# Selective scan: the skip term on TensorE, finished sums and part of the C split on ScalarE, one activation table set

**Profiler page.** One profiled execution on the slowest core, in us unless ns is written; L12 is line 12 of the kernel. 1 busy time (PEld: TensorE's weight loads), 2 busy tenths in 40 slices (PEclk: granted clock), 3 DMA queues, 4 the chain that ended last, 5 costly groups with the idle time before them and its releaser, 6 DMA issues. The chain is left out here.

```text
span 1927.0 us, 24366 instructions
## 1 busy us (share of the span) xinstructions
PE 1704.9 (88%) x7730; PEld 1038.8 (54%) x7730; DVE 1494.8 (78%) x2746; ACT 826.9 (43%) x1384; POOL 688.5 (36%) x419
## 2 busy tenths in 40 slices
PE   7888979777999995997788888888989999999997
PEld 2232323223677774885233333334768778788786
DVE  7999999999866666731788898884876776776677
ACT  5657464443414554321367777776521111111112
POOL 5898989996065544201130000000031320330100
PEclk8999989999999997998699999999989999999999
DMA  5344342331059996744443333320010000000002
GB/s 146 102 123 129 96 134 87 100 86 54 7 190 389 415 413 228 265 187 173 114 118 93 94 94 93 88 77 3 1 66 1 34 34 1 33 33 1 1 1 88
DMA packets 110702, 211.63 MB, mean 110 GB/s; under 512 B 18907, under 2 KB 35675, under 8 KB 109681
## 3 DMA queue, kind: packets, MB, share of 16 engines
q1 hardware_dynamic: 105457, 193.30, 30.5%
q0 software_dynamic: 5120, 16.78, 2.6%
HBM read 144.95 MB, written 62.65 MB: 108 GB/s over the span
## 5 line engine op out<-in xcount | busy, mean ns | idle before, releaser
L2022 DVE TENSOR_REDUCE att_top<-att_first 128x1 f32<-128x512 f32 x512 | 332.1, 686 | 70.3 <-PE att_first L1902 62.9
L561 DVE TENSOR_TENSOR_SCAN ssm_h<-ssm_da,ssm_dbx 128x512 f32<-128x512 f32 x256 | 304.6, 1207 | 6.4 <-ACT ssm_da L424 6.1
L294 POOL TENSOR_TENSOR ssm_dbx<-ssm_u,ssm_bbc 128x2048 f32<-128x2048 f32 x63 | 285.5, 4533 | 34.0 <-DVE ssm_h L561 30.8
L1984 ACT ACTIVATE att_prob<-att_second 128x1024 f32<-128x1024 f32 x256 | 248.1, 1022 | 87.5 <-PE att_second L1922 82.3
L651 PE MATMUL ssm_y<-ssm_hc,all_ident 128*128 128x512 f32 x396 | 224.3, 651 | 68.7 <-DVE ssm_hc L510 63.1
L424 ACT ACTIVATE ssm_da<-ssm_dt,ssm_minus_a 128x512 f32<-128x512 f32 x256 | 176.8, 691 | 188.7 <-DVE ssm_h L561 188.5
L2412 ACT ACTIVATE ffn_silu<-ffn_pg 128x256 f32<-128x256 f32 x112 | 43.2, 386 | 406.5 <-PE ffn_pg L129 406.5
L2277 POOL TENSOR_TENSOR pairs_raw<-pairs_raw,pairs_scales 128x512 f32<-128x512 f32 x42 | 42.3, 1042 | 489.7 <-DMA pairs_raw<-in_w 489.7
L1902 PE MATMUL att_first<-att_ks,att_qs 48*128 48x512 f32 x512 | 133.4, 510 | 65.2 <-DVE att_top L2022 50.5
L127 PE MATMUL ffn_pg<-pairs_wh,last_XH 128*128 128x512 f32 x448 | 176.7, 394 | 1.7 <-PEq L2080 1.7
L128 PE MATMUL ffn_pg<-pairs_wl,last_XH 128*128 128x512 f32 x448 | 176.5, 394 | 0.0
(11 more groups left out here) (335 smaller groups left out, 3570.2 us busy)
## 6 DMA issues: line engine op xcount, KB each, us to landing
all_X<-in_w SPq DMA_DIRECT2D x29, 769.0 KB, 10.2
ssm_bbc<-brow_dram SPq DMA_DIRECT2D x64, 256.0 KB, 4.1
ssm_cbs<-crow_dram SPq DMA_DIRECT2D x58, 256.0 KB, 3.5
att_qs<-qk_dram SPq DMA_DIRECT2D x192, 64.0 KB, 2.2
att_ks<-qk_dram SPq DMA_DIRECT2D x192, 64.0 KB, 2.2
sorted_x<-ssm_zero SPq DMA_DIRECT2D x47, 256.0 KB, 3.6
sorted_y<-exp_y SPq DMA_DIRECT2D x47, 256.0 KB, 10.5
mlps_raw<-in_w SPq DMA_DIRECT2D x14, 769.0 KB, 9.8
```

The costliest lines, as they stand in the source:

```text
L294: nc.gpsimd.tensor_tensor(dbx[:, n % 2], u[:, n // STATE % 2], bbc[:, n % RING, :].unsqueeze(1).to_broadcast([P, KC, NB]), ALU.mult).then_ ...
L561: nc.vector.tensor_tensor_scan(h[:, n % 2, c, :], da[:, i % 2, :], dbx[:, n % 2, c, :], 0.0, ALU.mult, ALU.add).then_inc(h_ready, 1)
L1984: nc.scalar.activation(prob[step % 2][:, js, :], p_second[second_place(step, pair) % 2][:], ACT.Exp, scale=DK ** -0.5).then_inc(exp_done, 1)
L2022: nc.vector.tensor_reduce(top[w % 2][:, qt, item:item + 1], p_first[first_place(m) % FIRSTS][:], AX.X, ALU.max).then_inc(max_done, 1)
```

**Old kernel.**

- median of 3 runs: 1930.8 us (1930.02 to 1931.08)
- span of the profiled execution: 1927.0 us
- first scan instruction starts: 32.67 us
- window 207 to 272 us: DVE busy 64.07 of 65.00, POOL 60.88, PE 54.30, ACT 35.07
- window 272 to 322 us: DVE busy 47.92 of 50.00, POOL 45.60, PE 40.79, ACT 28.43
- ACT table loads up to 420 us at Ln and at the `da` Exp: 4 and 4, 1283 ns each

**Reference program.**

```python
A = -jnp.exp(A_log)                                  # 512 channels x 16 states
xp = jnp.einsum('bld,rd->blr', x, x_proj_w)          # x: 4 x 512 x 512
dt_in, B, C = xp[..., :16], xp[..., 16:32], xp[..., 32:]
dt = jax.nn.softplus(jnp.einsum('blr,dr->bld', dt_in, dt_proj_w) + dt_proj_b)
dA = jnp.exp(dt[..., None] * A)
dBx = dt[..., None] * B[:, :, None, :] * x[..., None]
# over time: h = dA_t * h + dBx_t;  y = sum over the states of h * C_t
y = jnp.moveaxis(ys, 0, 1) + D * x
x = _layernorm(x + y)                                # so x enters as (D + 1) x
```

**Patch.** A table set that holds Exp and Ln is loaded once ahead. ACT makes four diagonal matrices of `D + 1`, TensorE adds their products with `x` into `y` during states 6, 9, 12 and 13 of each batch, and ACT copies the finished `y` over `x`. ACT also rounds C's rows of batches 1 to 3 (`high_c`), does batch 0's Relu, and takes the logarithm by chunk. GpSimd makes two of batch 0's four products `u = dt x`, and batch 0's chunks are finished in the order 1, 2, 3, 0. The diff without its semaphore declarations:

```diff
         RING = 4
         STEPS = BATCH * STATE
         LAST = KC - 1
+        AFTER_FIRST = (*range(1, KC), 0)
         SUMMED = (7, 8, 10, 11)
+        DIRECT = (6, 9, 12, 13)
         wx = sb("wx", [P, KC, ROWS])
         wdt = sb("wdt", [RANK, DIM])
         dtb = sb("dtb", [P, KC])
         alog = sb("alog", [P, KC, STATE])
         minus_a = sb("minus_a", [P, KC, STATE])
         d1 = sb("d1", [P, KC])
+        skip = sb("skip", [P, KC, P])
         zero = sb("zero", [P, DIM])
         rows = sb("rows", [ROWS, 2, NB])
         c_parts = sb("c_parts", [P, BATCH, NB], F32R)
...
 
             def masked_ln(b, c):
                 pool.wait_ge(mask_ready, made(b, c))
-                pool.wait_ge(ln_ready, b + 1)
+                pool.wait_ge(ln_ready, KC * b + c + 1)
                 nc.gpsimd.tensor_tensor(ln[:, c, :], ln[:, c, :], dt[:, b % 2, c, :], ALU.mult).then_inc(masked, 1)
 
             def scaled_x(b, c):
...
             def first_inputs():
 
                 pool.wait_ge(b_in[0], 16)
-                pool.wait_ge(u0_ready, KC)
+                pool.wait_ge(x_in[0], 16)
                 for c in range(1, KC):
+                    if c < LAST:
+                        pool.wait_ge(dt0_ready, AFTER_FIRST.index(c) + 1)
+                        nc.gpsimd.tensor_tensor(u[:, 0, c, :], dt[:, 0, c, :], g.XT[:, c, 0:NB], ALU.mult).then_inc(u0_pool, 1)
+                        pool.wait_ge(u0_pool, c)
+                    else:
+                        pool.wait_ge(u0_ready, 1)
                     mul = nc.gpsimd.tensor_tensor(dbx[:, 0, c, :], u[:, 0, c, :], bbc[:, 0, :], ALU.mult)
                     mul.then_inc(dbx0_ready if c < LAST else dbx_ready, 1)
+                pool.wait_ge(u0_ready, 2)
 
             def inputs(n):
                 pool.wait_ge(b_in[n % RING], 16 * (n // RING + 1))
...
 
         @block.scalar
         def _(act):
+            nc.scalar.preload_act_table_set("natural_log_exp_and_others")
             act.wait_ge(loaded, 112)
             nc.scalar.activation(minus_a[:], alog[:], ACT.Exp).then_inc(a_ready, 1)
+
+            def diagonal(c):
+                act.wait_ge(d1_ready, 1)
+                act.wait_ge(consts, 4)
+                nc.scalar.activation(skip[:, c, :], g.ident[:], ACT.Copy, scale=d1[:, c:c + 1]).then_inc(skip_ready, 1)
+
+            def high_c(b):
+                act.wait_ge(consts, 3)
+                nc.scalar.activation(c_parts[AT_C, b, :], aux[AT_C, :], ACT.Copy).then_inc(c_hi_ready, 1)
+
+            def finished(b, c):
+                if c < LAST:
+
+                    act.wait_ge(y_own, by_dve(STATE * (b + 1) - 1) + c + 1)
+                else:
+                    act.wait_ge(y_pool, by_pool(STATE * (b + 1)))
+                if b:
+                    act.wait_ge(u_ready, made(b, LAST))
+                else:
+                    act.wait_ge(u0_ready, 2)
+                    act.wait_ge(u0_pool, 2)
+                nc.scalar.activation(g.XT[:, c, b * NB:(b + 1) * NB], y[:, c, :], ACT.Copy).then_inc(y_read, 1)
 
             def copy_rows(b):
                 act.wait_ge(rows_ready, b + 1)
...
                 if b == 2:
 
                     act.wait_ge(low0_ready, c + 1)
-                    act.wait_ge(ln_ready, 1)
+                    act.wait_ge(ln_ready, KC)
                 if b > 2:
                     act.wait_ge(dt_summed, made(b - 2, c))
                 nc.scalar.activation(mag[:, b % 2, c, :], z_of(b, c), ACT.Abs, bias=dtb[:, c:c + 1]).then_inc(mag_ready, 1)
...
                     act.wait_ge(part0_ready, c + 1)
                 if b > 2:
                     act.wait_ge(dt_summed, made(b - 2, c))
-                nc.scalar.activation(pos[:, b % 2, c, :], z_of(b, c), ACT.Relu, bias=dtb[:, c:c + 1]).then_inc(pos_ready, 1)
+                nc.scalar.activation(pos[:, b % 2, c, :], z_of(b, c), ACT.Relu,
+                                     bias=dtb[:, c:c + 1]).then_inc(pos_ready if b else pos0_ready, 1)
 
             def exponential(b, c):
                 act.wait_ge(mag_ready, KC * b + c + 1)
...
                 act.wait_ge(e_ready, KC * b + c + 1)
                 if b == 1:
 
-                    act.wait_ge(dt0_ready, c + 1)
+                    act.wait_ge(dt0_ready, AFTER_FIRST.index(c) + 1)
                 else:
                     act.wait_ge(dt_summed, made(b - 1, c))
                 nc.scalar.activation(ln[:, c, :], mag[:, b % 2, c, :], ACT.Identity, bias=1.0).then_inc(one_ready, 1)
...
                 if b == 2:
 
                     act.wait_ge(da_ready, KC * STATE)
-                    act.wait_ge(u0_ready, c + 1)
+                    act.wait_ge(u0_ready, 2)
+                    act.wait_ge(u0_pool, 2)
                 if b > 2:
                     act.wait_ge(da_ready, KC * STATE * (b - 1))
                     act.wait_ge(u_ready, made(b - 2, c))
                 nc.scalar.activation(dt[:, b % 2, c, :], u[:, b % 2, c, :], ACT.Sign, scale=-1.0).then_inc(mask_ready, 1)
 
-            def logarithm(b):
-                act.wait_ge(e_ready, KC * (b + 1))
+            def logarithm(b, c):
+                act.wait_ge(e_ready, KC * b + c + 1)
                 if b:
 
-                    act.wait_ge(nrest_ready, made(b, LAST))
-                nc.scalar.activation(ln[:], mag[:, b % 2], ACT.Ln, bias=1.0).then_inc(ln_ready, 1)
+                    act.wait_ge(nrest_ready, made(b, c))
+                nc.scalar.activation(ln[:, c, :], mag[:, b % 2, c, :], ACT.Ln, bias=1.0).then_inc(ln_ready, 1)
 
             def copy_dt(b, c):
                 act.wait_ge(dt_summed, made(b, c))
                 nc.scalar.activation(dt[:, b % 2, c, :], aux[:], ACT.Copy).then_inc(dt_ready, 1)
 
+            for c in range(KC):
+                diagonal(c)
             copy_rows(0)
             for c in range(KC):
                 magnitude(0, c)
                 exponential(0, c)
-            logarithm(0)
+                positive(0, c)
+            for c in AFTER_FIRST:
+                logarithm(0, c)
             copy_rows(1)
+            high_c(1)
             for c in range(KC):
                 magnitude(1, c)
                 positive(1, c)
...
                 if i == 0:
                     act.wait_ge(a_ready, 2)
                 if n == 0:
-                    act.wait_ge(dt0_ready, c + 1)
+                    act.wait_ge(dt0_ready, AFTER_FIRST.index(c) + 1)
                 elif n % STATE == 0:
                     act.wait_ge(dt_ready, made(b, c))
                 nc.scalar.activation(da[:, i % 2, :], dt[:, b % 2, c, :], ACT.Exp,
...
                 if b + 2 < BATCH:
                     if j == 8:
                         copy_rows(b + 2)
+                        high_c(b + 2)
                     if j in (13, 17, 21, 25):
                         magnitude(b + 2, (j - 13) // 4)
                     if j in (14, 18, 22, 26):
                         positive(b + 2, (j - 14) // 4)
+                if b and j in (1, 2, 3, 9):
+                    finished(b - 1, (1, 2, 3, 9).index(j))
                 if b + 1 < BATCH:
                     if j < 4:
                         exponential(b + 1, j)
...
                         one(b + 1, j - 4)
                     if 9 <= j < 13:
                         negative_rest(b + 1, j - 9)
-                    if j == 15:
-                        logarithm(b + 1)
+                    if j in (15, 24, 27, 28):
+                        logarithm(b + 1, (15, 24, 27, 28).index(j))
                     if j in (16, 19, 20, 23):
                         mask(b + 1, (16, 19, 20, 23).index(j))
                     if j in (36, 40, 48, 52):
                         copy_dt(b + 1, (36, 40, 48, 52).index(j))
+            for c in range(KC):
+                finished(BATCH - 1, c)
 
         @block.vector
         def _(dve):
...
             def split_c(b):
                 dve.wait_ge(rows_copied, b + 1)
                 dve.wait_ge(consts, 3)
-                nc.vector.tensor_scalar(c_parts[AT_C, b, :], aux[AT_C, :], 1.0, 0.0, ALU.mult, ALU.add).then_inc(c_hi_ready, 1)
+                if b == 0:
+                    nc.vector.tensor_scalar(c_parts[AT_C, b, :], aux[AT_C, :], 1.0, 0.0, ALU.mult, ALU.add).then_inc(c_hi_ready, 1)
                 dve.wait_ge(c_hi_ready, b + 1)
                 nc.vector.tensor_tensor(c_parts[AT_LO, b, :], aux[AT_C, :], c_parts[AT_C, b, :].bitcast(F32),
                                         ALU.subtract).then_inc(c_lo_ready, 1)
-
-            def positive0(c):
-                dve.wait_ge(mag_ready, c + 1)
-                nc.vector.tensor_scalar(pos[:, 0, c, :], y[:, c, :], dtb[:, c:c + 1], 0.0, ALU.add,
-                                        ALU.max).then_inc(pos0_ready, 1)
 
             def rest0(c):
                 dve.wait_ge(e_ready, c + 1)
...
                 nc.vector.tensor_tensor(h[:, 1, c, :], h[:, 1, c, :], pos[:, 0, c, :], ALU.add).then_inc(part0_ready, 1)
 
             def masked_ln0(c):
-                dve.wait_ge(ln_ready, 1)
```

(47 more changed lines are left out.)

**Effect.** The edit saved 0.55% of the run time.

The changed kernel took 1919.95 us (median of 4 runs, 1917.79 to 1921.53) against 1930.41 us: a ratio of 0.9945, 95% interval 0.9929 to 0.996, so 7.7 to 13.7 us faster. The forecast of 1915.3 us was 4.7 us too low, inside its range. The profiled execution took 1917.79 us, span 1916.0 us.

The account below looks back on a forecast made before the run. VectorE was taken to set the scan's pace, with ACT binding the start. 7.8 + 2.1 + 5 - 1 + 1.6 = 15.5 us off 1930.8 gave 1915.3 us, range 1907 to 1922 us.

Parts of the forecast that it names:

- The sums and the rounding of C: Scan loop: twelve final sums leaving VectorE save about 7.8 us, three roundings of C save 2.1 us.
- TensorE's sixteen diagonal products and ACT's copies are free: Scan loop: sixteen matmuls of some 0.65 us fall into TensorE's waits; work taken over costs nothing if engines keep up.
- The table loads: Scan's 6.1 us waits for ACT: one table set and split logarithm return about 5 us, less about 1 for ACT's copies.
- The rival: Compiler still reloads tables around sixteen Ln pieces: 24 more loads, 31 us on ACT, about 1940 us; chance of slower 0.06.
- The start: Ahead of the scan: first scan moves from 32.67 us to near 31, a gain of 1.6 us.
- The bound: At the start ACT binds, with eight activations before its first scan exponential, so the gain is 1.6 us, not 5.
- The 5 us that VectorE was to shed there: At the start VectorE loses four Relus and two multiplies, 5 us, of which only 1.6 us was to be gained.

**Why the prediction was right, and where its sum was not.**

The kernel became faster, 1930.41 to 1919.95 us (ratio 0.9945, interval 0.9929 to 0.996), by what was forecast: VectorE sets the pace of the scan, and work taken off it comes off the time. **The main cause is the shorter loop: 425.4 us from the first to the last scan before, 409.9 after, 15.5 us less. Of this 6.4 us were lost again ahead of the loop, where VectorE's instructions stood still beside GpSimd's.** The first variance of the layer norm behind the loop comes 9.0 us earlier (456.9 against 465.9), and the measured 10.5 us agree with that within the interval (7.7 to 13.7).

The forecast was 15.5 us in all: 13.9 in the loop (7.8 + 2.1 + 5 - 1) and 1.6 at the start. The loop gave 1.6 us more than that and the start 8.0 us less. That the total came as near as 4.7 us is in part luck, since the two errors have opposite signs.

**The sums and the rounding of C, forecast at 7.8 + 2.1 us: right.** With the sums alone put back on VectorE the loop took 419.4 us instead of 409.9, and the kernel 1928.95 us, ratio 0.9982 to before. The 9.5 us are twelve sums, 7.8 us at 0.65 from one start to the next, and 1.7 us of longer waits, of which the view of waits books 0.8 (4.0 us in all instead of 3.2). That TensorE's sixteen diagonal products and ACT's copies are free also held: VectorE waits for ACT 0.6 us in the whole loop and for TensorE 0.2, and it lost the full price of the sums when they came back. (Each product is two records of 0.59 us and not one of 0.65, as the prediction has it, so TensorE took over about twice the work that was counted, and still cost nothing.) The rounding of C was not run alone; its three instructions take 0.72 us each, 2.2 us, in the loop before and are gone after.

**The table loads, forecast at 5 us less 1: the cause right, the size nearly.** Loading the one set ahead, with nothing else changed, took the scan's waits for ACT from 6.1 us to none, but shortened the loop by 3.3 us, since VectorE's waits for TensorE's spread of C's row over the partitions grew by 2.4 us. In one place this is plain: 2.05 us of waiting for ACT became 0.94 us of waiting for TensorE. A wait that is removed is worth its length only down to the next wait. More than half of the 2.4 us lies elsewhere, some 0.8 of it ahead of the first removed wait. That run took 1925.66 us, ratio 0.9969 (0.9954 to 0.9984). In the whole change these waits of TensorE shrank to 0.2 us: added up from one start of VectorE to the next, its 15.5 us in the loop are 7.8 us of sums, 2.2 of roundings and 5.6 of shorter waits, where the prediction had 4. The rival, that the compiler would still load tables around each of sixteen Ln pieces, did not come about: one load is left in the stage. The Trainium skill (ScalarE: Activation LUTs, What ACT_TABLE_LOAD costs) gives 1283 ns for a load whatever the set, and the traces agree: every load here shows 1283 ns. Of the drain of about 1380 ns that the same section adds for every switch, these traces show nothing: in the kernel before, the first load ahead of an Ln ended at 20.52 us and the Ln began at 20.53.

**The start, forecast as a gain of 1.6 us: this step failed.** The prediction counted four Relus and two multiplies less on VectorE, and ACT as the new bound, with a first scan near 31 us. The first scan started at 39.08 us, 6.4 us later than before and 8 us later than forecast. The step left out where the two multiplies went, to GpSimd, and that GpSimd's `dbx` products behind them (the inputs of the scans) no longer wait for all of VectorE's: both now run at the same time as VectorE's own work. Five of VectorE's 128x512 instructions with both operands in SBUF then took 1.63 to 1.75 us instead of 0.69, and a sixth 5.02 us, each ending about 0.55 us after the GpSimd instruction it lay over. That is 9.2 us too much, 1.9 of it beside the two multiplies that moved and 7.3 beside GpSimd's `dbx` products.

Two runs show the cause. With the multiplies back on VectorE, and GpSimd's `dbx` products behind them again, all of these records were 0.69 us and the first scan started at 31.16 us; the kernel took 1915.33 us, ratio 0.9916 (0.9897 to 0.9936). With only GpSimd's 4.5 us product held back until VectorE's last product was done, only the 5.02 us record fell to 0.69, and the first scan started at 34.94 us. ACT's work and the order of the chunks were the same in both, so they are not the reason.

The bound was misjudged too. In the kernel after, ACT itself waited 2.94 us for VectorE before its first exponential of the scan. With the multiplies back the first scan did start near 31 us, but not for the reason given: VectorE's input for it ended at 31.07 us (30.38 + 0.69) and ACT's first exponential already at 30.30, so VectorE still set the start:

```profile
29.56 0.74 ACT L456 ACTIVATE ssm_da<-ssm_dt,ssm_minus_a 128x512 f32<-128x512 f32 x1
```

The 5 us that VectorE was to shed there are 4.4 by the records, four Relus of 0.75 and two multiplies of 0.69.

The Trainium skill (SBUF — State Buffer, Who interferes with whom) says that a VectorE instruction with two SBUF inputs contends with a GpSimd instruction that reads SBUF, that the lock on their shared port pair is exclusive, and that the order of issue decides which of the two is blocked. The trace agrees: the record of 5.02 us began 0.02 us after GpSimd's of 4.50 and ended 0.54 us after it. The scan itself has one operand in PSUM and took 1.2 us beside the same GpSimd products.

**What the stall was worth.** Removing it brought the first scan forward by 7.9 us but the layer norm behind the loop by 6.1. While VectorE stood still, GpSimd finished its `dbx` product for step 1, the second state of the loop; without the stall VectorE waited 0.86 us at step 1. The profile puts that down to ACT's exponential, which had ended by 38.5 us. GpSimd's product is the first of two in

```profile
34.59 9.02 POOL L298 TENSOR_TENSOR ssm_dbx<-ssm_u,ssm_bbc 128x2048 f32<-128x2048 f32 x2
```

and by half of the 9.02 us ended at 39.1 us; the scan started at 39.22. That it was GpSimd is read from these times and was not tried.

As for the total, the gain over the change of bringing the multiplies back stands on profiles more than on medians: the two intervals, 0.9897 to 0.9936 and 0.9929 to 0.996, overlap at their ends, and each is a ratio to its own runs of the kernel before (1932.4 and 1930.41 us).

**What to carry to other kernels.**

Before work is moved from VectorE to GpSimd, list what VectorE does at that moment: instructions with both operands in SBUF stood still here beside GpSimd's, so the move can cost more than the work (two products of 0.69 us moved, the first scan 8 us later than with them back). Look also at what the move lets GpSimd start sooner: four of the six stalls lay over such products and not over the work that moved. Such a stall stands in the profile as busy time: look for one form with two durations, and lay the long ones over the other engine's records. Work moved to TensorE and ACT, which waited anyway, cost the loop nothing here. Price a removed wait only down to the one behind it.

**What the runs showed of the hardware.**

VectorE's record of an instruction that is held up grows; it shows no idle time. The same form took 0.69, 1.64 and 5.02 us within 12 us of one trace. GpSimd loses as well: its 128x512 products took 1.55 to 1.71 us in that stretch of the kernel after, and 1.28 to 1.31 us on average in the loop.

TensorE started the loop at half its clock, after waiting for VectorE. In the run with the multiplies back on VectorE, pairs of the same form in order of time:

```profile
35.08 2.04 PE L667 MATMUL ssm_y<-ssm_hc,all_ident 128*128 128x512 f32 x2 [6.33 <-DVE ssm_hc L543]
...
38.63 1.91 PE L667 MATMUL ssm_y<-ssm_hc,all_ident 128*128 128x512 f32 x2
...
43.63 1.02 PE L667 MATMUL ssm_y<-ssm_hc,all_ident 128*128 128x512 f32 x2
```

1.91 and then 1.02 us are the lower level of 1.2 GHz and the upper of 2.4 GHz; the granted clock averaged 0.66 of full speed from 25 to 45 us of this run, and 1.00 from 45 to 75 us. VectorE's wait of 0.42 us for the spread of C at 41.98 us lies right behind the slow ones, as does the 1.20 us wait at 43.63 us in the kernel before with the one table set loaded ahead. The kernel after had the slow start too:

```profile
43.01 2.04 PE L676 MATMUL ssm_y<-ssm_hc,all_ident 128*128 128x512 f32 x2 [13.30 <-DVE ssm_hc L552]
```

Its granted clock was 0.52 from 25 to 45 us, and there the same wait was 0.21 us, against 0.42 without the stall. So of the 5.02 us stall 0.2 us came back at this place; that the clock made the difference is not shown.
